# First attention of a two-layer block: output normalisation at the head of VectorE's next step, with TensorE's and VectorE's order of one step rearranged to match

## The chip, the cores and the metric

One core of a Trainium2 chip runs the whole program. The metric is device microseconds (us) of one execution; the median of three executions before the change is 2233.53 us. A profile of one further execution gives every instruction's start and duration. The engines are TensorE (PE, with its weight loads as PEld), VectorE (DVE), ScalarE (ACT), GpSimd (POOL) and SyncE (SP, which issues DMAs).

## What is computed

The program adds four layers to a residual stream of 4096 tokens by 256 features: a causal linear attention, a mixture of experts, a second attention (Nystroem) and the experts again. Only the first attention is touched by the change. Cut to that:

```python
def _feature_map(x):
    return jax.nn.elu(x) + 1.0
q = (x @ Wq.T + bq).reshape(b, t, H, DH).transpose(0, 2, 1, 3)   # k and v alike, H = 16, DH = 16
q = _feature_map(q)
k = _feature_map(k)
kv_cum = jnp.cumsum(jnp.einsum('bhtd,bhte->bhtde', k, v), axis=2)
numerator = jnp.einsum('bhtd,bhtde->bhte', q, kv_cum)
k_cum = jnp.cumsum(k, axis=2)
denominator = jnp.maximum(jnp.einsum('bhtd,bhtd->bht', q, k_cum), EPS)[..., None]
out = (numerator / denominator).transpose(0, 2, 1, 3).reshape(b, t, d)
return out @ Wo.T + bo
...
x = x + _L0_attn_a_ref(_layernorm(x, axis=-1), ...)
x = x + _L0_ffn_ref(_layernorm(x, axis=-1), ...)
```

The experts' router (logits, the two best of 16 experts, places in the experts' buffers) is worked out inside the attention's loop, as each token tile is finished.

## The kernel before

The 4096 tokens are 32 tiles of 128. `linear_attention` runs them through a pipeline: in step `it`, five stages work on tiles `it - LX` to `it - LE` (lags 0 to 5). Every engine has its own list of instructions for a step, written out by hand in `step`, and runs it strictly in that order; semaphores tie the lists together. `at_least(engine, semaphore, count)` makes the engine, and all that is queued behind on it, wait.

The names that matter, in words:

- **LX, layer norm**: VectorE's `variance` of `x` (three small operations and two tiny memsets), GpSimd's `rstd`, VectorE's `xln`.
- **LA, projections**: TensorE transposes `xln` into `b_t` and ScalarE copies it to `turned`; TensorE multiplies by `wqk` (called qk below, L413) and by `wv` (v, L460, into `b_v`); ScalarE makes `er`; VectorE makes `phi` (the feature map) and `vz` (v with its bias, L582); GpSimd makes `qm` from `phi`.
- **LB, attention of the tile**: TensorE's `scores` of half 0 and half 1 (L342, four matmuls each), VectorE's causal `mask` of each half into `sc` (L488), TensorE's `carried` (state of earlier tiles, L352), `heads` of each half (L362), `b_st` (the tile's sums, L436), and VectorE's `state` (L591, L592).
- **Output normalisation** of tile LB: VectorE's `den`, `rec` (a reciprocal of 128x256) and `oT` (L568 to L574), which need heads of half 1 to be done (`o_psum`).
- **LC**: TensorE multiplies `oT` by `wo` (y, L392, into `b_y`); VectorE adds `bias_o` and y to `x`, then takes the second layer norm (`variance`, GpSimd's `rstd2`, `xr`).
- **LD, LE**: TensorE transposes `xr` (L447), ScalarE copies it to `xrT`, TensorE makes the router's logits (L401).

`b_y`, `b_v`, `b_logits` and `b_counts` are the upper halves of the four PSUM banks whose lower halves hold the scores. So the lists keep TensorE from writing one half of such a bank while VectorE reads the other: v and y wait for masks and for `vz`, scores wait until `x` and the logits have been added.

For groups of eight tiles VectorE also runs the router's 32 small operations (`routing.vector`), one or two at each of the places `route(0)` to `route(11)` of a step, in four of every eight steps. A step without them is called plain below, one with them routed; there are 12 routed steps (three groups of four), after the first ten. In one routed step of each group TensorE also makes nine small matmuls (`routing.count`).

TensorE's list of a step before the change is: transposes of `xln` and `phi`, y, logits, scores 0, qk, carried, scores 1, heads 0, `b_st`, transposes of `xr`, heads 1, v. VectorE's is: mask 0, the two additions to `x`, the logits' bias, `variance` for LC, `variance` for LX, mask 1, `xln`, `xr`, `phi`, `den`, `rec`, `oT`, `vz`, `state`.

Of the kernel before, what the change touches and what calls it, by code (L numbers as in the profile page):

```python
# [10 lines left out]
ALU = mybir.AluOpType  # L11
# [6 lines left out]
DEN_EPS = 1e-6  # L18
# [94 lines left out]
def linear_attention(nc, core, x_in, wqkT, wvT, woT, bqk, bv, bo, rwT, rb):  # L113
# [10 lines left out]
    with ExitStack() as stack:  # L124
# [79 lines left out]
        with nc.Block() as block:  # L204
# [37 lines left out]
            def _(pool):  # L242
# [14 lines left out]
                def step(it, u, turn, live):  # L257
                    par = u % 2
                    if live(LC):
# [4 lines left out]
                    if live(LX):  # L264
                        i = it

                        at_least(pool, ln_chain, 3 * i + 3)
                        pool.tensor_tensor(rstd[:, par:par + 1], mv[:, par, 1:2], core.minus_half[:, :], ALU.pow).then_inc(ln_rstd, 1)
# [66 lines left out]
            def _(pe):  # L335
# [31 lines left out]
                def step(it, u, turn, live):  # L367
# [26 lines left out]
                    if live(LE):  # L394
                        i = it - LE
                        at_least(pe, xrT_ready, i + 1)
                        at_least(pe, logits_read, i)
                        if u == DONE + 2 and live(LE + GT + 1):
                            routing.count(pe, turn - 1, b_counts)
                        for k in range(KD):  # L400
                            ins = pe.matmul(b_logits, xrT[:, k, :], rw[:, k, :], start=(k == 0), stop=(k == KD - 1))  # L401
                        ins.then_inc(logits_psum, 1)
# [4 lines left out]
                    if live(LA):  # L407
# [7 lines left out]
                        ins.then_inc(qk_psum, 1)  # L415
                    if live(LB):
# [8 lines left out]
                        if live(LC):  # L425
                            at_least(pe, x_chain, 4 * (it - LC) + 1)
                        if live(LE):
                            at_least(pe, logits_read, it - LE + 1)
# [1384 lines left out]
```

## Time and profile before

| what | us |
|---|---|
| three runs | 2231.7, 2233.53, 2240.24 |
| profiled execution, its own time | 2236.69 |
| its span, first to last instruction | 2234.9 |
| from the first mask (27.40) to the last router logits (433.45) | 406.05 |

In the whole span TensorE is busy 1936.6 us (87%), VectorE 1214.7 (54%), ScalarE 793.9 (36%), GpSimd 828.9 (37%). The mean granted clock of TensorE is 0.934 of its full 2.4 GHz; the granted clock takes two levels, full and half (1.2 GHz). The first attention's loop is under a fifth of the span; the rest is the same program before and after. A step here is counted from one mask of half 0 to the next, as its first row in each step.

### The profile page before, as it was taken

How to read it: one execution, taken by the hardware profiler on the slowest of the kernel's cores; microseconds unless marked ns; L12 is line 12 of the kernel's file. 1: busy time of each engine (PE TensorE's matmuls, PEld its weight loads, DVE VectorE, ACT ScalarE, POOL GpSimd, SP SyncE). 2: the span in 40 equal slices, each digit the busy share in tenths (PEclk: the TensorE clock that was granted, in tenths of full speed). 3: DMA queues.
4: the chain of work that ended last, by engine and by line, in shares of the span. 5: the costliest groups of instructions: out<-in, count | busy, mean ns of one | idle time of the engine just before them, and what ended most of it. 6: DMA issues, size and time to landing. Idle time of an engine off the chain costs nothing. (4 is left out here: it accounts for less than half of the span.)

```text
span 2234.9 us, 46765 instructions
## 1 busy us (share of the span) xinstructions
PE 1936.6 (87%) x18632; PEld 1727.3 (77%) x18632; DVE 1214.7 (54%) x3068; ACT 793.9 (36%) x1393; POOL 828.9 (37%) x635
## 2 busy tenths in 40 slices
PE   5888887649999999948998988988982999999998
PEld 4666666439999999936866866866861999999997
DVE  4777777624444444415466567567572544445443
ACT  2222222134445554413323233232230544455443
POOL 2223333446655556611001211211203465555564
PEclk9999999769999999979999899899995899999999
DMA  9400011134444444350000000000101444444442
GB/s 367 196 12 23 33 40 35 51 114 128 110 106 123 108 127 127 63 149 1 2 1 20 24 17 20 21 21 20 41 10 55 135 128 100 114 119 114 127 115 24
DMA packets 108530, 175.61 MB, mean 79 GB/s; under 512 B 13776, under 2 KB 89040, under 8 KB 106320
## 3 DMA queue, kind: packets, MB, share of 16 engines
q1 hardware_dynamic: 79184, 135.32, 18.1%
q0 software_dynamic: 29184, 38.03, 8.8%
q8 instruction: 113, 1.85, 0.3%
q14 instruction: 49, 0.40, 0.1%
HBM read 104.31 MB, written 69.01 MB: 78 GB/s over the span
## 5 line engine op out<-in xcount | busy, mean ns | idle before, releaser
L955 PE MATMUL psum<-f_e_w_high,f_e_hT_high 128*128 128x256 f32 x640 | 182.6, 285 | 8.0 <-DVE f_e_y L1057 4.0
L955 PE MATMUL psum<-g_e_w_high,g_e_hT_high 128*128 128x256 f32 x640 | 182.6, 285 | 8.0 <-DVE g_e_y L1057 4.0
L984 ACT ACTIVATE f_e_h<-psum,expert_b 128x640 f32<-128x640 f32 x128 | 102.0, 797 | 242.9 <-PE psum L942 242.9
L984 ACT ACTIVATE g_e_h<-psum,expert_b 128x640 f32<-128x640 f32 x128 | 102.0, 797 | 241.5 <-PE psum L942 230.0
L956 PE MATMUL psum<-f_e_w_low,f_e_hT_high 128*128 128x256 f32 x640 | 179.2, 280 | 0.0
L956 PE MATMUL psum<-g_e_w_low,g_e_hT_high 128*128 128x256 f32 x640 | 179.1, 280 | 0.0
L957 PE MATMUL psum<-f_e_w_high,f_e_hT_low 128*128 128x256 f32 x640 | 179.1, 280 | 0.0
L957 PE MATMUL psum<-g_e_w_high,g_e_hT_low 128*128 128x256 f32 x640 | 179.0, 280 | 0.0
L940 PE MATMUL psum<-g_e_tokT_high,g_e_w_high 128*128 128x320 f32 x512 | 163.4, 319 | 1.5 <-issue 1.5
L940 PE MATMUL psum<-f_e_tokT_high,f_e_w_high 128*128 128x320 f32 x512 | 163.3, 319 | 1.5 <-DVE f_e_tokT_low L1015 1.5
L942 PE MATMUL psum<-g_e_tokT_high,g_e_w_low 128*128 128x320 f32 x512 | 159.4, 311 | 0.0
L942 PE MATMUL psum<-f_e_tokT_high,f_e_w_low 128*128 128x320 f32 x512 | 159.4, 311 | 0.0
L941 PE MATMUL psum<-g_e_tokT_low,g_e_w_high 128*128 128x320 f32 x512 | 159.2, 311 | 0.0
L941 PE MATMUL psum<-f_e_tokT_low,f_e_w_high 128*128 128x320 f32 x512 | 159.2, 311 | 0.0
L1045 DVE TENSOR_TENSOR f_e_hT_low<-f_e_h,f_e_hT_high 128x640 fp32r<-128x640 f32 x128 | 103.9, 822 | 91.0 <-ACT f_e_hT_high L988 88.9
L1045 DVE TENSOR_TENSOR g_e_hT_low<-g_e_h,g_e_hT_high 128x640 fp32r<-128x640 f32 x128 | 103.9, 822 | 89.1 <-ACT g_e_hT_high L988 87.0
L885 POOL TENSOR_TENSOR f_e_w_low<-expert_w,f_e_w_high 128x2048 fp32r<-128x2048 f32 x16 | 73.5, 4595 | 196.4 <-ACT f_e_w_high L994 196.4
L885 POOL TENSOR_TENSOR g_e_w_low<-expert_w,g_e_w_high 128x2048 fp32r<-128x2048 f32 x16 | 73.5, 4596 | 194.9 <-ACT g_e_w_high L994 194.9
L900 POOL DMA_INDIRECT x_middle<-f_e_y,f_e_row_at x80 | 127.1, 1588 | 37.4 <-issue 21.1
L900 POOL DMA_INDIRECT out<-g_e_y,g_e_row_at x80 | 127.1, 1588 | 37.3 <-issue 21.3
L955 PEld LDWEIGHTS psum<-f_e_w_high,f_e_hT_high 128*128 128x128 f32 x640 | 120.4, 188 | 14.5 <-DVE f_e_hT_low L1045 7.3
L955 PEld LDWEIGHTS psum<-g_e_w_high,g_e_hT_high 128*128 128x128 f32 x640 | 120.3, 188 | 14.6 <-DVE g_e_y L1057 7.3
(274 smaller groups left out, 5254.0 us busy)
## 6 DMA issues: line engine op xcount, KB each, us to landing
expert_w<-in_w SPq DMA_DIRECT2D x64, 1024.0 KB, 9.2
slots_dram<-a_zero SPq DMA_DIRECT2D x2, 10400.0 KB, 47.5
f_e_tok<-slots_dram SPq DMA_DIRECT2D x16, 650.0 KB, 10.5
g_e_tok<-slots_dram SPq DMA_DIRECT2D x16, 650.0 KB, 10.5
x_tokens_a<-in_x SPq DMA_DIRECT2D x4, 1024.0 KB, 9.8
x_middle<-x_tokens_a SPq DMA_DIRECT2D x8, 512.0 KB, 3.3
x_tokens_b<-x_middle SPq DMA_DIRECT2D x4, 1024.0 KB, 9.9
out<-x_tokens_b SPq DMA_DIRECT2D x8, 512.0 KB, 2.9
```

Source lines behind the costliest of these rows:

```text
L885: pool.tensor_tensor(w1_low[:, :, :], w1b[:, :, :], w1_high[:, :, :].bitcast(F32), ALU.subtract).then_inc(w1_split, 1)
L900: pool.indirect_dma_start(out=target[:, :], out_offset=bass.IndirectOffsetOnAxis(ap=row_at[:, v, t:t + 1], axis=0), in_=y[:, v, t, :], in_ ...
L940: pe.matmul(out, high, tokT_high[:, v, k, s], start=(k == 0), stop=False)
L941: pe.matmul(out, high, tokT_low[:, v, k, s], start=False, stop=False)
L942: ins = pe.matmul(out, low, tokT_high[:, v, k, s], start=False, stop=(k == KD - 1))
L955: pe.matmul(out, high, w2_high[:, v, c, :], start=(c == 0), stop=False)
L956: pe.matmul(out, high, w2_low[:, v, c, :], start=False, stop=False)
L957: ins = pe.matmul(out, low, w2_high[:, v, c, :], start=False, stop=(c == KF - 1))
L984: act.activation(h[:, c % RING, :].rearrange("p (a b) -> p a b", a=2), psum[:, 2 * (c % 2):2 * (c % 2) + 2, 0:HALF], ACT.Gelu, bias=b1b[:, ...
L1045: dve.tensor_tensor(hT_low[:, c, :], h[:, c % RING, :], hT_high[:, c, :].bitcast(F32), ALU.subtract).then_inc(h_split, 1)
```

## The change

VectorE takes `den`, `rec` and `oT` not at the end of the step in which the heads are made but at the head of the next one (the stage moves from LB to LC, so that y, which is in LC, stands in the same step as before). The rest of VectorE's list becomes: mask 0, `variance` for LX, the addition of `bias_o`, `vz`, `xln`, mask 1, the addition of y, the logits' bias, `variance` for LC, `phi`, `xr`, `state`. TensorE's list becomes: transposes, scores 0, qk, v, carried, y, logits, scores 1, heads 0, `b_st`, transposes of `xr`, heads 1. GpSimd makes `rstd` before `rstd2`. The router's places keep their numbers, but 5 and 6, 7 and 8, 9 and 10, and 11 and the next step's 0 now stand next to each other. No operation is added or left out.

TensorE's list:

```diff
-                    at_least(pe, s_ready, 2 * min(max(it - LB, 0), NT) if isinstance(it, int) else 2 * (it - LB))
-                    at_least(pe, v_ready, min(it - LA, NT) if isinstance(it, int) else it - LA)
-                    if live(LC):
-                        i, q = it - LC, (par + LC) % 2
-                        at_least(pe, o_ready, i + 1)
-                        at_least(pe, x_chain, 4 * (i - 1) + 1)
-                        for k in range(KD):
-                            ins = pe.matmul(b_y, oT[:, q, k, :], wo[:, k, :], start=(k == 0), stop=(k == KD - 1))
-                        ins.then_inc(y_psum, 1)
...
+                    at_least(pe, s_ready, 2 * min(it - LB, NT))
+                    at_least(pe, x_chain, 4 * min(it - 1 - LC, NT - 1) + 1)
+                    at_least(pe, logits_read, it - LE)
...
                     if live(LB):
                         i, q = it - LB, (par + LB) % 2
                         at_least(pe, qm_ready, i + 1)
...
+                        if live(LB):
+                            at_least(pe, s_ready, 2 * (it - LB) + 1)
+                        at_least(pe, v_ready, i)
+                        for k in range(KD):
+                            ins = pe.matmul(b_v, turned[:, par, 0, k, :], wv[:, k, :], start=(k == 0), stop=(k == KD - 1))
+                        ins.then_inc(v_psum, 1)
...
                         at_least(pe, s_ready, 2 * i + 1)
...
+                        at_least(pe, v_ready, min(it - LA + 1, NT))
+                    if live(LC):
+                        i, q = it - LC, (par + LC) % 2
+                        at_least(pe, o_ready, i + 1)
+                        for k in range(KD):
+                            ins = pe.matmul(b_y, oT[:, q, k, :], wo[:, k, :], start=(k == 0), stop=(k == KD - 1))
+                        ins.then_inc(y_psum, 1)
```

VectorE's list:

```diff
                 def step(it, u, turn, live):
                     par = u % 2
                     route(0, u, turn, live)
+                    if live(LC):
+                        i, q = it - LC, (par + LC) % 2
+                        dve.wait_ge(o_psum, i + 1)
+                        dve.tensor_scalar(den[:, :], b_o[:, 256:512], DEN_EPS, None, ALU.max).then_inc(o_chain, 1)
...
+                    route(1, u, turn, live)
                     if live(LB):
                         mask(it - LB, 0)
-                    route(1, u, turn, live)
+                    route(2, u, turn, live)
+                    if live(LX):
...
+                        variance(x[:, it, :], stats[:, par, :], mv[:, par, :], ln_chain, 3 * it)
+                    route(3, u, turn, live)
...
+                    if live(LC):
+                        dve.wait_ge(y_psum, it - LC + 1)
+                    if live(LE):
+                        dve.wait_ge(logits_psum, it - LE + 1)
+                    if live(LB):
+                        mask(it - LB, 1)
...
-                    if live(LB):
-                        i, q = it - LB, (par + LB) % 2
-                        at_least(dve, o_psum, i + 1)
-                        dve.tensor_scalar(den[:, :], b_o[:, 256:512], DEN_EPS, None, ALU.max).then_inc(o_chain, 1)
...
```

VectorE's list at the seam of two plain steps, first before the change: `a_phi` is the feature map of tile LA, `a_den`, `a_rec`, `a_oT` the normalisation, `a_sc` the mask of half 0 that opens the next step.

```order
L562 SCALAR_TENSOR_TENSOR a_phi<-a_er 128x512 [waits a_qm_ready,a_o_psum,a_er_ready]
L568 TENSOR_SCALAR a_den<-psum 128x256 [waits a_o_psum]
...
L570 RECIPROCAL a_rec<-a_den 128x256 [waits a_o_chain]
...
L574 TENSOR_TENSOR a_oT<-psum,a_rec 128x256 [waits a_y_psum,a_o_chain]
L582 TENSOR_TENSOR a_vz<-psum,a_bias_v 128x8x2x16 [waits a_o_psum,a_st_psum,a_v_psum]
L591 TENSOR_TENSOR a_state<-psum,const 128x2x32 [waits a_st_psum]
L592 TENSOR_TENSOR a_state<-psum,const 128x2x32
...
L488 TENSOR_TENSOR a_sc<-psum,const 128x1024 [waits a_o_psum,a_s_psum]
```

The normalisation stands here ahead of `vz` and `state`. The same seam in the changed kernel (whose line numbers differ a little) reads as follows, from `phi` of one step to the mask of half 0 of the next:

```order
L571 SCALAR_TENSOR_TENSOR a_phi<-a_er 128x512 [waits a_qm_ready,a_o_psum,a_er_ready]
L581 TENSOR_SCALAR a_xr<-x_tokens_a,a_mv,a_rstd 128x256 [waits xn_kept0,a_xrT_psum,a_r_rstd]
L590 TENSOR_TENSOR a_state<-psum,const 128x2x32 [waits a_st_psum]
L591 TENSOR_TENSOR a_state<-psum,const 128x2x32
L505 TENSOR_SCALAR a_den<-psum 128x256 [waits a_o_psum]
...
L507 RECIPROCAL a_rec<-a_den 128x256 [waits a_o_chain]
...
L511 TENSOR_TENSOR a_oT<-psum,a_rec 128x256 [waits a_y_psum,a_o_chain]
...
L484 TENSOR_TENSOR a_sc<-psum,const 128x1024 [waits a_o_psum,a_s_psum]
```

The normalisation still stands between `phi` and the next mask of half 0, but `vz` no longer stands behind it; `xr` and `state` stand ahead of it.

TensorE's list from the transposes on in a plain step, before the change: `a_oT` with `a_wo` is y, `a_xrT` with `a_rw` the logits, `a_qm` with `a_phi` scores, `a_turned` with `a_wqk` qk.

```order
L382 MATMUL psum<-const,a_phi 128x128 [waits a_phi_ready]
L382 MATMUL psum<-const,a_phi 128x128
L392 MATMUL psum<-a_wo,a_oT 128x256 [waits a_o_ready,a_x_chain,a_v_ready,a_s_ready]
L392 MATMUL psum<-a_wo,a_oT 128x256
L401 MATMUL psum<-a_rw,a_xrT 128x16 [waits a_logits_read,a_xrT_ready]
L401 MATMUL psum<-a_rw,a_xrT 128x16
L342 MATMUL psum<-a_qm,a_phi 128x256 [waits a_qm_ready]
...
L413 MATMUL psum<-a_turned,a_wqk 128x128 [waits a_er_ready,a_turned_ready]
...
L352 MATMUL psum<-a_phi,a_state 32x128 [waits a_st_ready,a_o_ready]
```

The y matmuls stand here right behind the transposes. In the changed kernel, where `a_wv` with `a_turned` is v, the list is:

```order
L382 MATMUL psum<-const,a_phi 128x128 [waits a_phi_ready]
L382 MATMUL psum<-const,a_phi 128x128
L342 MATMUL psum<-a_qm,a_phi 128x256 [waits a_logits_read,a_qm_ready,a_x_chain,a_s_ready]
...
L401 MATMUL psum<-a_turned,a_wqk 128x128 [waits a_er_ready,a_turned_ready]
...
L408 MATMUL psum<-a_wv,a_turned 128x256 [waits a_v_ready,a_s_ready]
...
L352 MATMUL psum<-a_phi,a_state 32x128 [waits a_st_ready,a_o_ready]
...
L424 MATMUL psum<-a_wo,a_oT 128x256 [waits a_o_ready,a_v_ready,a_s_ready]
```

The y matmuls moved from ahead of scores 0 to behind carried; v moved from the end of the step to behind qk, where it now waits for mask 0 of the same step (`a_s_ready`); scores 0 now follow the transposes at once and wait for `qm`.

## Rows read from the trace of the kernel before

**Rows 1.** Waits of the first attention, 27 to 434 us: total, times, longest.

```profile
PE psum L392 <- DVE a_vz L582: 57.6, 31, 2.6
```

**Rows 2.** Timeline of VectorE, one plain step: start, duration, instruction, idle before.

```profile
134.51 1.23 DVE L488 TENSOR_TENSOR a_sc<-psum,const 128x1024 f32<-128x1024 f32 x1 [2.08 <-PE psum L342]
135.65 0.41 DVE L511 TENSOR_TENSOR x_tokens_a<-x_tokens_a,a_bias_o 128x256 f32 x1
136.17 0.42 DVE L514 TENSOR_TENSOR x_tokens_a<-x_tokens_a,psum 128x256 f32 x1
...
137.30 0.15 DVE L482 TENSOR_SCALAR a_mv<-a_mv 128x1 f32<-128x1 f32 x1
...
137.43 0.43 DVE L477 BATCH_NORM_STATS2 a_stats<-x_tokens_a 128x6 f32 x1
...
138.28 1.23 DVE L488 TENSOR_TENSOR a_sc<-psum,const 128x1024 f32<-128x1024 f32 x1
...
139.74 0.41 DVE L553 TENSOR_SCALAR a_xr<-x_tokens_a,a_mv,a_rstd 128x256 f32 x1
140.06 0.68 DVE L562 SCALAR_TENSOR_TENSOR a_phi<-a_er 128x512 f32<-128x512 f32 x1
140.73 0.42 DVE L568 TENSOR_SCALAR a_den<-psum 128x256 f32<-128x256 f32 x1
...
142.97 0.42 DVE L574 TENSOR_TENSOR a_oT<-psum,a_rec 128x256 f32<-128x256 f32 x1
143.31 0.42 DVE L582 TENSOR_TENSOR a_vz<-psum,a_bias_v 128x256 f32<-128x256 f32 x1
...
143.78 0.22 DVE L592 TENSOR_TENSOR a_state<-psum,const 128x64 f32<-128x64 f32 x1
```

**Rows 3.** Timeline of TensorE over the same step.

```profile
134.29 2.05 PE L413 MATMUL psum<-a_turned,a_wqk 128*128 128x128 f32 x16
136.27 1.08 PE L352 MATMUL psum<-a_phi,a_state 32*32 32x128 f32 x32
137.28 0.71 PE L342 MATMUL psum<-a_qm,a_phi 32*128 32x256 f32 x8
...
140.59 1.13 PE L460 MATMUL psum<-a_wv,a_turned 128*128 128x256 f32 x4
141.56 0.38 PE L377 MATMUL psum<-const,a_xln 128*128 128x128 f32 x2
141.78 0.38 PE L382 MATMUL psum<-const,a_phi 128*128 128x128 f32 x2
143.83 1.10 PE L392 MATMUL psum<-a_wo,a_oT 128*128 128x256 f32 x4 [1.67 <-DVE a_vz L582]
144.77 0.51 PE L401 MATMUL psum<-a_rw,a_xrT 128*128 128x16 f32 x4
145.21 0.71 PE L342 MATMUL psum<-a_qm,a_phi 32*128 32x256 f32 x8
```

**Rows 4.** Timeline of GpSimd, the same step: qm, two halves.

```profile
140.82 1.18 POOL L276 TENSOR_TENSOR a_qm<-a_phi,const 128x256 f32<-128x256 f32 x2 [1.93 <-DVE a_phi L562]
```

**Rows 5.** Windows of two plain steps: length, busy by engine, PEclk, DMA share, GB/s.

```profile
110.09:122.97 12.88, 11.21 (x164) 9.24 (x165) 9.18 (x25) 3.16 (x10) 2.62 (x5) 0.90 0.01 2
...
134.51:146.07 11.56, 9.89 (x163) 7.93 (x163) 9.14 (x24) 3.16 (x10) 2.62 (x5) 1.00 0.01 1
```

**Rows 6.** Windows of the 19 plain steps (27.40:146.07, 201.81:249.75, 303.30:351.73, 405.61:417.63).

```profile
sum 227.06, PE 192.34 PEld 153.41 DVE 170.40 ACT 59.07 POOL 66.68; mean PE 48.09 PEld 38.35 DVE 42.60 ACT 14.77 POOL 16.67
```

**Rows 7.** Windows of the 12 routed steps (146.07:201.81, 249.75:303.30, 351.73:405.61).

```profile
sum 163.17, PE 132.88 PEld 106.48 DVE 125.11 ACT 38.20 POOL 50.14; mean PE 44.29 PEld 35.49 DVE 41.70 ACT 12.73 POOL 16.71
```

**Rows 8.** Windows, four routed steps at PEclk 1.00, one of each kind.

```profile
sum 52.03, PE 41.02 PEld 32.81 DVE 41.67 ACT 12.73 POOL 16.66; mean PE 10.26 PEld 8.20 DVE 10.42 ACT 3.18 POOL 4.16
```

**Rows 9.** Timeline of VectorE: two router operations back to back.

```profile
433.77 0.29 DVE L668 TENSOR_TENSOR a_r_eq<-a_r_logits,a_r_top 128x128 f32<-128x128 f32 x1
434.10 0.29 DVE L671 SCALAR_TENSOR_TENSOR a_r_key<-a_r_eq,const 128x128 f32<-128x128 f32 x1
```

More of the change, by code:

```diff
@@ L424, in step @@
                         at_least(pe, s_ready, 2 * i + 1)
[L425 to L428, printed above, removed]
-                        if u == DONE + 2 and live(LE + GT + 1):
-                            routing.wait_counts_taken(pe, turn - 1)
+                        at_least(pe, v_ready, min(it - LA + 1, NT))
[6 more added lines that the diff above has]
+                    if live(LE):
+                        i = it - LE
+                        at_least(pe, xrT_ready, i + 1)
+                        if u == DONE + 2 and live(LE + GT + 1):
+                            routing.count(pe, turn - 1, b_counts)
+                        for k in range(KD):
+                            ins = pe.matmul(b_logits, xrT[:, k, :], rw[:, k, :], start=(k == 0), stop=(k == KD - 1))
+                        ins.then_inc(logits_psum, 1)
+                    if live(LB):
+                        i, q = it - LB, (par + LB) % 2
                         scores(i, q, 1)
@@ L452, in step @@
                         heads(u, q, 1).then_inc(o_psum, 1)
-                    if live(LA):
-                        i, q = it - LA, (par + LA) % 2
-                        if not live(LB):
-                            if live(LC):
-                                at_least(pe, x_chain, 4 * (it - LC) + 1)
-                        at_least(pe, v_ready, i)
-                        for k in range(KD):
-                            ins = pe.matmul(b_v, turned[:, par, 0, k, :], wv[:, k, :], start=(k == 0), stop=(k == KD - 1))
-                        ins.then_inc(v_psum, 1)
                 pipeline(pe, NT, LE, GT, step, loop=False)
@@ new lines, in step @@
+                    if live(LE):
+                        dve.wait_ge(logits_psum, it - LE + 1)
+                    if live(LB):
+                        mask(it - LB, 1)
+                    if live(LC):
+                        i = it - LC
+                        dve.wait_ge(biased, i + 1)
+                        dve.tensor_tensor(x[:, i, :], x[:, i, :], b_y, ALU.add).then_inc(x_chain, 1)
+                    if live(LE):
+                        dve.tensor_tensor(routing.logits[:, (u - LE) % GT, :], b_logits, bias_r[:, :], ALU.add).then_inc(logits_read, 1)
@@ new lines, in step @@
+                    if u == DONE + 2 and live(LE + GT + 1):
+                        for n in routing.TAKE_COUNTS:
+                            routing.vector(dve, turn - 1, n, b_counts)
+                    if u == DONE and live(LE + GT - 1):
+                        dve.wait_ge(logits_read, GT * turn)
+                    route(4, u, turn, live)
+                    if live(LC):
+                        i, q = it - LC, (par + LC) % 2
+                        dve.wait_ge(x_chain, 4 * i + 1)
+                        variance(x[:, i, :], stats2[:, q, :], mv2[:, q, :], x_chain, 4 * i + 1)
```

105 lines of the change are left out of this document (38 added, 67 removed).

## The prediction

> **What bounds the kernel now.** I read the waits of the first attention first, since nothing outside it is touched. There the largest wait of TensorE is y (L392) for `vz` of VectorE: 57.6 us in 31 steps, 1.86 us a step [rows 1]. Then I read one plain step on both engines, at the full clock level, to see what closes the circle. On VectorE mask 0 starts at 134.51 and `vz` at 143.31 [rows 2], 8.80 us without a gap. `vz` takes 0.42, TensorE starts y 0.10 later, at 143.83; the logits follow at 144.77 and scores 0 at 145.21 [rows 3]; the next mask 0 starts at 146.07 [rows 5], 0.86 after its scores. 8.80 + 0.42 + 0.10 + 0.94 + 0.44 + 0.86 = 11.56, the length of the step [rows 5]. So a step is a ring through both engines: VectorE's nine operations from mask to `vz`, then three groups of TensorE while VectorE is idle (2.08 us before the mask [rows 2]). TensorE's own work is 11.56 less its stall ahead of y (from about 142.00, 0.22 after the last transposes began at 141.78, to 143.83 [rows 3], 1.83), 9.73 us. A change can give up to 1.8 us a step, or nothing, as it makes the ring shorter or only another one.
>
> Two more things stand in the windows. The step from 110.09 took 12.88 us at a mean granted clock of 0.90, against 11.56 at 1.00 [rows 5]: a spell at the half level (1.2 GHz) costs about 1.3 us. The 19 plain steps took 227.06 us [rows 6]; 19 x 11.56 = 219.6, so 7.4 us of them are such spells. The 12 routed steps took 163.17 us [rows 7], 54.39 for a group of four; one of each kind at the full level make 52.03 [rows 8]. So a group holds 52.03 - 46.24 = 5.79 us of routing and 2.36 of half-level clock.
>
> **The change part by part.** The rings after the change follow from the two lists and the same rows.
>
> The first ring goes through VectorE's seam. From mask 0 to v: the mask lasts 1.23 [rows 2], and TensorE sees it 0.10 later (as `vz` to y above): 1.33. From v to carried 0.97 (140.59 to 141.56), carried to y 1.01 (136.27 to 137.28), y to logits 0.94, logits to scores 1 0.44 [rows 3]: 3.36. Scores 1 to mask 1: 0.86. Mask 1 to the addition of y 1.14 (134.51 to 135.65), from there to the end of `variance` 1.13 (136.17 to 137.30), to `phi` 0.13 (137.30 to 137.43): 2.40 [rows 2]. `phi` 0.67, `xr` 0.32, `state` twice 0.13 (the two follow `vz` at 0.34 and 0.13: 143.31 to 143.78), `den` and `rec` 2.24 (140.73 to 142.97), `oT` 0.34, and mask 0 again: 3.83 [rows 2]. Sum 1.33 + 3.36 + 0.86 + 2.40 + 3.83 = **11.78 us**, 0.22 more than before.
>
> The second ring leaves at `phi` through GpSimd: `phi` 0.68, `qm` 1.18 and about 0.1 on either side [rows 2, 4], then scores 0 0.65, qk 1.98 (134.29 to 136.27 [rows 3]), then v to `phi` as above (3.36 + 0.86 + 2.40). Sum 2.06 + 0.65 + 1.98 + 6.62 = 11.31. It is shorter, so the first ring sets the pace: scores 0 will be done half a microsecond before VectorE comes to mask 0.
>
> What goes and what comes, then. The wait of y for `vz` goes: `vz` is ready 1.72 after v starts (1.13 + 0.07 for v, 0.42 + 0.10 for `vz`), y comes at 1.98. In its place TensorE waits in three places: for `phi` between its two transposes (0.5: heads 1 end 6.67 after v starts, as 3.36 + 3.31, the 3.31 from scores 1 at 137.28 to v at 140.59 [rows 3]; with 0.22 of `xln` 6.89, `phi` is seen at 7.40), for `qm` ahead of scores 0 (1.0), and for mask 0 ahead of v (0.5). They come to 2.05, the stall of before and the 0.22. Behind v is queued everything, so the last wait moves y, the logits and mask 1.
>
> The two waits of VectorE for y and the logits ahead of mask 1 cost nothing: both end before scores 1, for which that mask waits anyway. `variance` for LX and `bias_o` lie between mask 0 and `vz`, 1.14 + 0.98 + about 0.35 = 2.47 after the mask, when v's result is due at 2.53; without that cover they would cost their 1.3. GpSimd's exchange of `rstd` and `rstd2` costs nothing; it sat idle 1.93 before `qm` [rows 4]. SyncE's stores of `x` start later in the step, and nothing waits for them before the loop ends. GpSimd's scatters stay behind `qm` and `xr`'s copy.
>
> Clock in the plain steps. Before, the level fell, in some of the steps, after a stall that kept TensorE 1.67 us without a matmul, and stayed full in the others [rows 3, 5]. After, the longest single stall is 1.0 and work of 0.2 to 0.4 lies ahead of it. No row shows such a pattern; the two bounds are no spells (0) and those of before (7.4 us). I take none, since it is nearer to the steps of before that kept the full level. The Trainium skill ("TensorE: Matmul & The Clock Gate", the section on psum-queue depth-cycling) speaks against that: a TensorE that idles briefly but often between groups of matmuls keeps changing its level. By it the plain steps would keep their 7.4 us or more, and the sum below would be at least 11.2 instead of 3.8. Plain steps: 19 x 11.78 = 223.8, against 227.06: **-3.2 us**, bounds -3.2 and +4.2.
>
> Routed steps. Before, two of a group's operations at place 11 and two at place 0 were hidden behind VectorE's wait for scores 0; now they stand in the ring, four operations of 0.2 to 0.33 (a large one that waits for the one ahead takes 434.10 - 433.77 = 0.33 [rows 9]): +0.9. Operations that now stand back to back cannot hide the wait for the one ahead: of ten such pairs, four are large at 0.13 each (0.33 against the 0.2 that 5.79 us make for each of some 30 operations, an estimate), the rest about 0.1: +1.1. Those at places 2 and 3 now stand ahead of `vz` and partly in the shadow of v: -0.5. So routing is 5.8 + 0.9 + 1.1 - 0.5 = 7.3 a group; bounds 5.8 (as before) and 9.0 (all of it in the ring, and each alone at 0.33). The half-level clock there: routing ahead of `phi` and behind it lengthens the waits for `phi` and mask 0 to 1.5 to 2 us, as long as the stalls after which the level fell before; I take the 2.4 of before, bounds 1 and 5. A group: 4 x 11.78 + 7.3 + 2.4 = 56.8 against 54.39; three groups **+7.2 us**, bounds (53.9 and 61.1) -1.5 and +20.
>
> Sum: -3.2 + 7.2 = +4.0 us. The profiled execution's own time was 2236.69, its span 2234.9, so 2240.7 on its scale; it was 3.2 above the median of the three runs, 2233.53, and on that scale the forecast is **2237 us**, a change of +0.2%. A measurement of this kernel tells some 0.5%, 11 us, from no change.
>
> **The rivals.**
>
> *The seam is no bound* (faster). If `xr`, `state`, `den`, `rec` and `oT` take 0.5 less than their rows, mask 0 is ready when its scores are, v does not wait, and the second ring of 11.31 rules: 19 x 11.31 = 214.9 (-12.2), and routing behind `phi` gets cover: 4 x 11.31 + 5.8 + 2.4 = 53.4, three groups -2.9. Together -15: 2218. Decided by whether TensorE waits for mask 0 ahead of v. For it speaks that the two rings are only 0.47 apart; against it that the seam is pitches of one engine that change little (mask 1.23, reciprocal chain 2.24).
>
> *The clock falls more often* (slower). Three stalls in place of one bring the half level into plain steps, as often as before (7.4 us) and twice as often in the routed ones (3 x 2.4 = 7.1): 4.0 + 14.5 = +18.5, 2252. Decided by the granted clock of plain steps: below 0.96 as a mean it holds. The rule of the skill named above would give this. For it: TensorE's idle time per step grows by 0.22. Against: no stall of a plain step is as long as those before.
>
> *Nothing is won because y was not the bound* is excluded by [rows 1, 5], where the ring adds up.
>
> **How the numbers follow.** Chances: forecast 0.58, seam no bound 0.17, clock 0.25. The forecast's own range, from the bounds with not all of them at one end, is 2226 to 2248. The two rivals reach 2218 and 2252; the range 2220 to 2253 leaves out some 0.2. Faster by over 0.5% (below 2222) is most of the first rival and a little of the forecast, 0.15; slower (above 2245) is most of the second and a little of the forecast, 0.23; between them 0.62.
>
> **What would show it.** In plain steps of the changed kernel at clock 1.00: mask 0 to mask 0 in 11.8; y no longer waiting for `vz`; scores 0 waiting for `qm` about 1.0; v waiting for mask 0 about 0.5; VectorE idle some 2.3 ahead of mask 1. The three groups of routed steps should take 56 to 58 each, with the clock below 1.00 in some of them, and the plain steps near 1.00. The forecast is wrong if plain steps take under 11.4 or over 12.1, or if groups leave 54 to 60.

## The result and the profile after

The changed kernel takes 2285.35 us (median of four runs, 2268.31 to 2290.3) against 2236.89 for the kernel before on the same chip: a ratio of 1.0213, 95% interval 1.0157 to 1.0268. It is slower by some 48 us where 2237 us, within 0.5% of before, was forecast. The profiled execution took 2284.19 us, its span is 2282.4, the mean granted clock 0.925 (0.934 before).

First the waits of TensorE in the first attention of the changed kernel (what waits, for what, us in total, times, longest). They answer to [rows 1].

```profile
PE psum L342 <- POOL a_qm L276: 36.0, 32, 1.3
PE psum L408 <- DVE a_sc L484: 24.2, 18, 4.1
PE psum L382 <- DVE a_phi L571: 15.5, 30, 1.4
...
PE psum L424 <- DVE a_vz L531: 2.2, 3, 0.7
```

The wait of y (now L424) for `vz` is gone, 57.6 us before and 2.2 now. In its place stand three others, at the places that were forecast: scores 0 for `qm`, v for mask 0 and the transposes for `phi`. Their longest single wait, 4.1 us, is longer than any that was forecast.

Windows tell how much of the loss lies in the loop. The first two rows are two steps of the changed kernel, at the full clock level and below it; the next two groups are the 19 plain and the 12 routed steps ([rows 5] to [rows 7] have the same of before; the column behind the length is busy time by engine, then the granted clock).

```profile
116.20:128.77 12.57, 10.36 (x164) 7.86 (x164) 9.45 (x26) 3.16 (x10) 3.23 (x5) 1.00 0.01 2
103.05:116.20 13.15, 11.65 (x167) 9.22 (x167) 9.41 (x26) 3.16 (x10) 3.23 (x5) 0.91 0.01 2
...
27.79:154.31 126.52, 107.97 (x1545) 84.14 (x1546) 91.54 (x230) 30.82 (x98) 30.46 (x48) 0.92 0.45 185
214.96:268.76 53.80, 45.12 (x613) 34.76 (x614) 37.57 (x98) 10.46 (x32) 20.48 (x28) 0.88 0.08 27
329.53:382.42 52.89, 44.22 (x613) 34.22 (x614) 37.62 (x97) 10.46 (x32) 20.47 (x28) 0.90 0.08 28
...
sum 245.98, PE 205.30 PEld 158.93 DVE 175.08 ACT 54.42 POOL 75.81; mean PE 51.32 PEld 39.73 DVE 43.77 ACT 13.60 POOL 18.95
...
154.31:214.96 60.65, 48.43 (x666) 37.51 (x665) 44.55 (x132) 14.91 (x49) 13.83 (x22) 0.89 0.05 15
268.76:329.53 60.77, 45.73 (x662) 34.40 (x661) 44.56 (x132) 14.91 (x49) 20.45 (x29) 0.94 0.09 32
382.42:441.22 58.80, 47.07 (x662) 35.55 (x661) 44.52 (x133) 13.00 (x42) 20.05 (x29) 0.91 0.09 30
sum 180.22, PE 141.23 PEld 107.45 DVE 133.63 ACT 42.81 POOL 54.33; mean PE 47.08 PEld 35.82 DVE 44.54 ACT 14.27 POOL 18.11
```

A plain step with the clock at full level takes 12.57 us; it took 11.56 before, and 11.78 was forecast. The plain steps together take 245.98 (227.06 before, 223.8 forecast), the routed ones 180.22 (163.17 and 170.4). So the 31 steps lost 18.9 + 17.1 = 36.0 us of the 47.5 between the two profiled executions. The last steps up to the first load of the experts' tokens lost another 5.1 (54.46 us from the last first-half mask before, 59.54 after), and the start of the first step 0.4. The remaining 6.1 lie in the part of the program that is the same: over the eleven profiles of this study it took 1755.1 to 1770.1 us, whatever the kernel, so 6 us there say nothing. A profile shows one execution and not the median one: below, it is the fastest of those measured for `xr` behind `oT`, for the changed kernel's list written out, for `phi` ahead of `xr` and for `qm` ahead of `rstd2`, and the slowest for the last experiment.

Where do the 0.79 us above the forecast come from in a plain step? The timeline of VectorE over one step at the full level (start, duration, instruction, idle time before and what ended it) answers to [rows 2]:

```profile
111.61 0.69 DVE L571 SCALAR_TENSOR_TENSOR a_phi<-a_er 128x512 f32<-128x512 f32 x1
112.75 0.69 DVE L581 TENSOR_SCALAR a_xr<-x_tokens_a,a_mv,a_rstd 128x256 f32 x1 [0.44 <-POOL a_rstd L268]
113.36 0.21 DVE L590 TENSOR_TENSOR a_state<-psum,const 128x64 f32<-128x64 f32 x1
...
113.63 0.41 DVE L505 TENSOR_SCALAR a_den<-psum 128x256 f32<-128x256 f32 x1
...
115.85 0.42 DVE L511 TENSOR_TENSOR a_oT<-psum,a_rec 128x256 f32<-128x256 f32 x1
116.20 1.22 DVE L484 TENSOR_TENSOR a_sc<-psum,const 128x1024 f32<-128x1024 f32 x1
...
121.80 1.23 DVE L484 TENSOR_TENSOR a_sc<-psum,const 128x1024 f32<-128x1024 f32 x1 [2.38 <-PE psum L342]
...
124.18 0.69 DVE L571 SCALAR_TENSOR_TENSOR a_phi<-a_er 128x512 f32<-128x512 f32 x1
```

The same moments on GpSimd, which answer to [rows 4]:

```profile
111.73 0.98 POOL L268 TENSOR_TENSOR a_rstd<-a_mv,minus_half 128x1 f32<-128x1 f32 x1 [5.92 <-DVE a_mv L478]
112.68 1.23 POOL L276 TENSOR_TENSOR a_qm<-a_phi,const 128x256 f32<-128x256 f32 x2
```

In the kernel before, all 32 `rstd2` have these durations (shortest, median and longest, in ns):

```profile
L263 POOL TENSOR_TENSOR a_rstd<-a_mv,minus_half x32: 547/566/581, 42.1 to 429.8; 128x1 f32<-128x1 f32 x32
```

And on TensorE, which answer to [rows 3]:

```profile
114.05 0.71 PE L342 MATMUL psum<-a_qm,a_phi 32*128 32x256 f32 x8 [1.26 <-POOL a_qm L276]
...
117.47 1.13 PE L408 MATMUL psum<-a_wv,a_turned 128*128 128x256 f32 x4 [0.72 <-DVE a_sc L484]
...
120.94 0.71 PE L342 MATMUL psum<-a_qm,a_phi 32*128 32x256 f32 x8
```

Going round the forecast's first ring: mask 0 to v 1.27 (1.33 forecast), v to scores 1 3.47 (3.36), scores 1 to mask 1 0.86 (0.86), mask 1 to `phi` 2.38 (2.40), `phi` to mask 0 116.20 - 111.61 = 4.59 (3.83). Four of the five terms are right within 0.11 and the last, `phi` to mask 0, is 0.76 too short. In it, `phi` to `state` takes 1.75 instead of 0.99. GpSimd's `rstd2`, one number a partition, takes 0.98 us beside `phi`; before the change the median of that instruction was 0.57. VectorE therefore waits 0.44 us for it. Then `xr` runs beside `qm` and takes 0.69 instead of 0.41 [rows 2]. 0.44 + 0.28 are 0.72 of the 0.76. The forecast's second ring grew too: from `phi` to scores 0 the forecast had 0.68 + 1.18 + 0.2 = 2.06, and it takes 2.44 here, since `rstd2` also stands ahead of `qm`.

One more place shows in the waits of VectorE: `a_den` waits twice for nothing that the profile names ("issue"), 4.2 us in all. VectorE's list runs as a loop whose body holds eight steps; at the turn of the loop (VectorE, then TensorE):

```profile
211.95 0.42 DVE L505 TENSOR_SCALAR a_den<-psum 128x256 f32<-128x256 f32 x1 [2.01 <-issue]
...
```

```profile
216.23 2.08 PE L408 MATMUL psum<-a_wv,a_turned 128*128 128x256 f32 x4 [4.10 <-DVE a_sc L484]
```

Since the first operation of the loop's body is now the normalisation, the turn stands in the ring, and v waits 4.10 us for mask 0. It then runs in 2.08 instead of 1.13, the half level of the clock, and this plain step takes 15.07 us at a mean clock of 0.73. Behind the other turn v waits 4.08, and the step takes 14.16. Before the change the first operation was mask 0, which waited for TensorE anyway: at the same turn (201.81) it waited 2.30 us for its scores, hardly more than the 2.08 of a plain step [rows 2].

### The profile page after: what moved, and what is told of

The parts are those of the page before. It is cut to its first block and busy times, and to the rows that moved or that the text cites. A ratio compares the mean times of both kernels' runs of the same rounds, so it can differ in the third digit from the quotient of the medians.

```text
span 2282.4 us, 46763 instructions
## 1 busy us (share of the span) xinstructions
PE 1971.5 (86%) x18632; PEld 1743.3 (76%) x18632; DVE 1226.9 (54%) x3068; ACT 793.8 (35%) x1393; POOL 845.6 (37%) x635
```

## The experiments

All ratios are against the kernel before on the same chip, with 95% intervals. A "loop" below is the time from the first to the last mask of half 0 in the profile: 390.2 us before, 426.2 after the change.

### xr moved away from GpSimd's work

`xr` goes to the place right behind `xln`, for the tile one step older, so that nothing of GpSimd runs beside it (its copy on GpSimd moves too). Everything else is the changed kernel.

```diff
+                    if live(LD):
+                        i, q = it - LD, (par + LD) % 2
+                        at_least(dve, r_rstd, i + 1)
+
+                        at_least(dve, xrT_psum, i - 1)
+                        at_least(dve, xr_kept, i - 1)
+                        dve.tensor_scalar(xr[:, q, :], x[:, i, :], mv2[:, q, 0:1], rstd2[:, q:q + 1],
+                                          ALU.subtract, ALU.mult).then_inc(xr_ready, 1)
                     if live(LC):
                         dve.wait_ge(y_psum, it - LC + 1)
...
-                    if live(LC):
-                        i, q = it - LC, (par + LC) % 2
-                        at_least(dve, r_rstd, i + 1)
...
```

> The changed kernel with xr taken out of the seam: VectorE makes it one step later, after xln, in its idle time ahead of mask 1; GpSimd's copy of xr moves with it. Theory A (GpSimd beside VectorE: rstd2 takes 0.97 instead of 0.55 us beside phi, so xr waits 0.45 for it, and xr itself takes 0.69 instead of 0.41 beside qm): the whole 1.1 us from phi's end to state goes out of the ring, plain steps at the full clock level fall from 12.57 to about 11.5 to 11.7 us, the kernel by 25 to 35 us, to about 2255. Rival B (xr costs only its 0.32 and the rest of the loss is the half-level clock after three stalls): plain steps at the full level stay near 12.25 and the kernel gains at most 10 us.

Measured: 2257.32 us (ten runs), ratio 1.006 [1.0027, 1.0093]; loop 408.4. A plain step at the full level, v in it, and VectorE's operations:

```profile
111.75:123.29 11.54, 10.10 (x164) 7.79 (x163) 9.04 (x25) 3.15 (x10) 3.24 (x5) 1.00 0.01 2
```

```profile
113.23 1.03 PE L408 MATMUL psum<-a_wv,a_turned 128*128 128x256 f32 x4
```

```profile
119.84 0.69 DVE L579 SCALAR_TENSOR_TENSOR a_phi<-a_er 128x512 f32<-128x512 f32 x1
120.45 0.22 DVE L590 TENSOR_TENSOR a_state<-psum,const 128x64 f32<-128x64 f32 x1
...
126.50 0.41 DVE L546 TENSOR_SCALAR a_xr<-x_tokens_a,a_mv,a_rstd 128x256 f32 x1
```

`xr` takes 0.41 again, `state` follows `phi` at 0.61, and the step is back at 11.54. One operation of VectorE, moved, takes the loss from 2.1% to 0.6%. It is not all of the loss: loop and total remain above those of before. Nor is 11.54 the ring of before again, close as it is to 11.56: v starts 113.23 - 111.75 = 1.48 behind mask 0, where it starts 1.27 behind when it has waited for it, so the seam no longer sets the pace here. What is left is the forecast's second ring, through `qm`, put at 11.31; `phi` to scores 0 takes 2.39 in it instead of 2.06.

### xr behind oT: the forecast's own ring

The preceding experiment also takes `xr` out of the seam, so its ring is shorter than the one that was forecast. Here the same block stands between `oT` and mask 0, so the seam has every operation that the forecast counted, but `xr` is not beside `qm` and does not wait for `rstd2`.

```diff
                         at_least(dve, y_psum, i - 1)
                         dve.tensor_tensor(oT[:, q, :, :].rearrange("p k t -> p (k t)"), b_o[:, 0:256], rec[:, :], ALU.mult).then_inc(o_ready, 1)
+                    if live(LD):
+                        i, q = it - LD, (par + LD) % 2
+                        at_least(dve, r_rstd, i + 1)
...
                     route(1, u, turn, live)
                     if live(LB):
                         mask(it - LB, 0)
```

> The changed kernel with xr left in the seam, but behind oT, right ahead of mask 0, when GpSimd's rstd2 and qm are over; the copy of xr moves with it. No work is taken off VectorE's ring. Theory A: xr takes 0.41 again and waits for nothing, so plain steps at the full level fall by 0.45 + 0.28, from 12.57 to about 11.8 us, the kernel by 20 to 25 us. Rival B: xr costs the same wherever it stands in the seam, plain steps stay at 12.5 and the kernel within 6 us of the changed one.

Measured: 2268.47 us (four runs), ratio 1.0154 [1.0101, 1.0206]; loop 406.9. VectorE's seam, then GpSimd's `rstd2` of the same step, then the sum of the 19 plain steps:

```profile
118.97 0.69 DVE L579 SCALAR_TENSOR_TENSOR a_phi<-a_er 128x512 f32<-128x512 f32 x1
119.58 0.22 DVE L590 TENSOR_TENSOR a_state<-psum,const 128x64 f32<-128x64 f32 x1
...
122.41 0.40 DVE L518 TENSOR_SCALAR a_xr<-x_tokens_a,a_mv,a_rstd 128x256 f32 x1
122.73 1.22 DVE L484 TENSOR_TENSOR a_sc<-psum,const 128x1024 f32<-128x1024 f32 x1
```

```profile
119.09 0.97 POOL L272 TENSOR_TENSOR a_rstd<-a_mv,minus_half 128x1 f32<-128x1 f32 x1 [6.42 <-DVE a_mv L478]
```

```profile
sum 226.80, PE 192.78 PEld 145.56 DVE 169.15 ACT 55.85 POOL 73.26; mean PE 48.19 PEld 36.39 DVE 42.29 ACT 13.96 POOL 18.32
```

`phi` to mask 0 takes 122.73 - 118.97 = 3.76, against 3.83 forecast; plain steps take 11.76, against 11.78, and 14 of the 19 ran at 1.00. `rstd2` is as slow as in the changed kernel, 0.97, but nothing in the seam waits for it. v starts 1.27 behind mask 0 again, with hardly a wait, since the ring through `qm` is as long here. So the first ring was added up rightly, and what was missing from it is GpSimd. The totals do not show the step's gain as clearly: the expected 20 to 25 us came out as 17 between the two medians and 0.6% (13 us) between the two ratios, whose intervals overlap. It also says something of the clock: scores 0 wait 1.21 us for `qm` in each of these steps, the transposes 0.23, and the level stayed full in most. Of the 3.4 us that the plain steps took above 19 x 11.76, 3.2 lie in the two steps behind the loop's turns (13.38 each).

The routed steps did not get better (180.1). Their time by kind can be read from four steps of the two experiments that ran at the full level (the first two of the kernel above, the others of this one):

```profile
366.14:381.01 14.87, 11.74 (x177) 9.24 (x175) 12.09 (x35) 4.22 (x15) 5.91 (x9) 1.00 0.10 37
411.07:424.22 13.15, 11.19 (x170) 8.51 (x168) 10.68 (x37) 3.15 (x10) 4.56 (x7) 1.00 0.03 12
```

```profile
379.85:392.21 12.36, 9.23 (x154) 6.73 (x153) 9.79 (x28) 3.16 (x10) 4.11 (x6) 1.00 0.01 2
392.21:407.79 15.58, 12.25 (x183) 9.52 (x182) 11.87 (x37) 4.20 (x15) 5.76 (x8) 1.00 0.21 70
```

Less the plain step of the same kernel they are 3.3, 1.6, 0.6 and 3.8: some 9.3 us of routing a group, where 7.3 was forecast and 9.0 was the upper bound. In the changed kernel itself three of the four kinds ran at the full level:

```profile
382.42:397.38 14.96, 10.92 (x167) 8.23 (x166) 12.01 (x35) 4.42 (x15) 5.54 (x8) 1.00 0.08 30
283.72:296.44 12.72, 10.05 (x161) 7.51 (x161) 9.86 (x28) 3.16 (x10) 4.56 (x7) 1.00 0.03 9
296.44:311.96 15.52, 11.53 (x176) 8.75 (x175) 11.79 (x37) 4.14 (x15) 5.40 (x8) 1.00 0.17 57
```

### The kernel before with phi ahead of xr

The other direction: in the kernel before, `xr` and `phi` change places, so that `xr` runs beside `qm` as after the change.

```diff
-                    if live(LC):
-                        i, q = it - LC, (par + LC) % 2
-                        at_least(dve, r_rstd, i + 1)
...
-                        dve.tensor_scalar(xr[:, q, :], x[:, i, :], mv2[:, q, 0:1], rstd2[:, q:q + 1],
-                                          ALU.subtract, ALU.mult).then_inc(xr_ready, 1)
-                    route(8, u, turn, live)
...
                         dve.scalar_tensor_tensor(phi[:, q, :, :], er[:, q, 0, :, :], 1.0, er[:, q, 1, :, :],
                                                  ALU.min, ALU.add).then_inc(phi_ready, 1)
+                    route(8, u, turn, live)
+                    if live(LC):
+                        i, q = it - LC, (par + LC) % 2
+                        at_least(dve, r_rstd, i + 1)
...
```

> The kernel before with phi and xr exchanged, so that xr stands beside GpSimd's qm there too and nothing else changes. Theory A: xr takes 0.69 instead of 0.41 us, plain steps at the full level grow from 11.56 to about 11.85, the kernel by some 6 to 10 us. Rival B: 11.56 stays, no change beyond 4 us.

Measured: 2253.45 us (six runs), ratio 1.0071 [1.0035, 1.0106]; loop 404.4. The plain steps missed the expectation: at the full level they kept 11.56. VectorE, then GpSimd, in a plain step:

```profile
114.83 0.68 DVE L553 SCALAR_TENSOR_TENSOR a_phi<-a_er 128x512 f32<-128x512 f32 x1
115.43 0.40 DVE L562 TENSOR_SCALAR a_xr<-x_tokens_a,a_mv,a_rstd 128x256 f32 x1
```

```profile
115.59 1.29 POOL L276 TENSOR_TENSOR a_qm<-a_phi,const 128x256 f32<-128x256 f32 x2 [1.61 <-DVE a_phi L553]
```

`rstd2` had long been made here, so `xr` started 0.16 us ahead of `qm`, kept its 0.40, and it was `qm` that grew, from 1.18 to 1.29 [rows 4]. In the changed kernel `qm` started 0.07 ahead of `xr`, and `xr` grew. In these rows the one that starts first keeps its time. In three of the 12 routed steps, where a router operation stands between `phi` and `xr`, `xr` took 0.72. The routed steps together rose from 163.2 to 173.8, far more than three times 0.3; their mean clock fell from 0.93 to 0.88, and no run shows why. So the total, 11.6 us above before where 6 to 10 were expected, came out near the expectation and not for its reason.

### The loop's turn

The changed kernel with VectorE's list written out in full; the only edit is `loop=False`:

```diff
-                pipeline(dve, NT, LE, GT, step)
+                pipeline(dve, NT, LE, GT, step, loop=False)
```

> The changed kernel with VectorE's steps all written out instead of a loop over groups of eight. Theory: the two idle times of 2.0 us ahead of den at the loop's turns vanish, and the half-level clock that followed them, 5 to 10 us together. Rival: what VectorE waits for there is the fetch of instructions as such, so code that is written out waits as much or more, and the time stays within 4 us or rises.

Measured: 2279.44 us (four runs), ratio 1.0196 [1.0148, 1.0243]; loop 424.0. The wait of `den` for "issue" is gone, and the two steps with the turn fell from 16.79 and 17.57 to 15.19 and 13.84, routed steps together from 180.2 to 177.8. But the plain steps came out at 246.2, as before the edit, and the intervals of the two totals overlap. The edit has a price of its own:

```profile
105.30:118.05 12.75, 10.27 (x164) 7.77 (x163) 9.36 (x24) 3.15 (x10) 3.17 (x5) 1.00 0.01 3
```

Written out, a plain step at the full level takes 12.75 instead of 12.57: mask 1 starts 1.03 us behind scores 1, against 0.86 in the steps that ran as a loop. Over the 24 steps of the loop that is some 4 us, an estimate from these two rows. So the wait is shown, and it goes when the list is written out. What it costs by itself is not shown: the loop's time fell by 2.2 us in spite of those 4, and the clock differs between the two executions.

The control, the same edit in the kernel before, where the turn falls into a wait:

> The kernel before with VectorE's steps all written out instead of a loop: the control for the same edit on the changed kernel, whose two idle times of 2.0 us ahead of den went away with it. Theory: before the change the loop's turn fell into VectorE's wait for scores 0, 2.1 us long, which hid it; the time stays within 5 us of before. Rival: the loop's turn cost the kernel before as much, and it gains 5 to 10 us too.

Measured: 2241.79 us (ten runs), ratio 0.9995 [0.9963, 1.0026]; loop 389.1. There the edit costs and gains nothing that can be told from none.

Both remedies together, `xr` behind `xln` and no loop:

> The changed kernel with both edits: xr one step later in VectorE's idle time, and VectorE's steps written out. Theory: the two losses are apart, so the loop from the first mask to the last takes 6 us less than the 408.4 with xr moved alone, and the two routed steps that took over 16 us at the loop's turns take 13 to 14. Rival: the turns' idle time only ran ahead of another wait, and the loop stays at 406 to 410.

Measured: 2253.0 us (ten runs), ratio 1.0066 [1.0034, 1.0097]; loop 406.4. The loop fell by 2.0 us where 6 were expected, which is what the rival said. The routed steps fell from 177.0 to 171.4, but the plain steps rose from 231.4 to 235.0: written out, a plain step at the full level takes 11.71 instead of 11.54, and ten of the 19 have a granted clock of 0.90 or below, against eight. That is no gain that can be told from none.

### GpSimd makes qm ahead of rstd2

With `xr` gone from the seam, nobody needs `rstd2` before the next step, so in the preceding kernel GpSimd's `rstd2` goes behind the two halves of `qm`.

```diff
-                    if live(LC):
-                        i, q = it - LC, (par + LC) % 2
-
-                        at_least(pool, x_chain, 4 * i + 4)
-                        pool.tensor_tensor(rstd2[:, q:q + 1], mv2[:, q, 1:2], core.minus_half[:, :], ALU.pow).then_inc(r_rstd, 1)
...
+                        at_least(pool, x_chain, 4 * i + 4)
+                        pool.tensor_tensor(rstd2[:, q:q + 1], mv2[:, q, 1:2], core.minus_half[:, :], ALU.pow).then_inc(r_rstd, 1)
```

> The kernel with both edits, and GpSimd making qm ahead of rstd2. Theory: with xr out of the seam the ring through qm sets TensorE's pace together with VectorE's seam; qm no longer stands behind an rstd2 of 0.97 us, starts 0.3 earlier, and plain steps at the full level go from 11.54 to about 11.3 to 11.45, the kernel by 3 to 8 us. Rival: the seam of VectorE alone sets the pace, and nothing changes beyond 3 us.

Measured: 2243.77 us (ten runs), ratio 1.0021 [0.9995, 1.0047]; loop 390.7. The wait of scores 0 for `qm` in the preceding kernel, and in this one; then the sums of the plain steps, in the same order:

```profile
PE psum L342 <- POOL a_qm L280: 34.8, 32, 1.2
```

```profile
PE psum L342 <- POOL a_qm L275: 28.6, 32, 1.0
```

```profile
sum 235.03, PE 198.10 PEld 153.18 DVE 167.60 ACT 58.90 POOL 74.70; mean PE 49.52 PEld 38.30 DVE 41.90 ACT 14.73 POOL 18.68
```

```profile
sum 221.54, PE 189.63 PEld 144.55 DVE 167.53 ACT 58.90 POOL 66.24; mean PE 47.41 PEld 36.14 DVE 41.88 ACT 14.72 POOL 16.56
```

The step at full level is the same in both (11.61 to 11.71, and 11.60). Nearly all of the 13.5 us is the clock: in the preceding kernel ten of the 19 plain steps have a granted clock of 0.90 or below, here 14 of 19 keep 0.99 or more. These are two profiled executions; over all ten of each kernel the mean granted clock of the span is 0.930 and 0.933, and the medians are 9.2 us apart. The gain is larger than the 3 to 8 us expected, and its mechanism is not the shorter ring that was expected, since the step at the full level kept its length. With it the order of the change is level with the kernel before.

### The router's operations in VectorE's idle time

VectorE still idles ahead of mask 1 in each step, 73.7 us in 31 waits or 2.4 us each, and the router's operations stand in the seam. In the preceding kernel they move into that idle time, in four blocks at one place, behind `xr` and ahead of mask 1, one step later; the twelve places go. The trace shows blocks of 8, 5, 8 and 12 instructions (the last is 10 entries of the router's list, one of them three instructions). Nothing is left out; the last group is routed behind the loop, and GpSimd's scatters start a step later.

```diff
-                def route(k, u, turn, live):
+                def route(u, turn, live):
...
+                    if u == DONE + 1 and live(LE + GT):
+                        dve.wait_ge(logits_read, GT * turn)
+                        for n in routing.CHOOSE[:8]:
+                            routing.vector(dve, turn - 1, n)
...
-                    route(0, u, turn, live)
...
+                    route(u, turn, live)
                     if live(LC):
                         dve.wait_ge(y_psum, it - LC + 1)
...
-                    route(11, u, turn, live)
```

> The kernel with the three edits, and the router's operations taken out of VectorE's seam: they run in blocks of 8, 5, 8 and 10 in VectorE's idle time ahead of mask 1 of four steps, one step later than before (the counts stay where they are). Theory: what is left of the loss is routing that stands in the ring, 8 to 9 us for a group of four steps; in the idle time of 2 us it costs 2 to 3, so the three groups together take some 18 us less, about 150, and the kernel ends below before, near 2225. Rival: the blocks are longer than the idle time and back to back cost 0.33 each, so groups stay within 6 us of those with routing in the seam.

Measured: 2218.2 us (ten runs), ratio 0.9925 [0.9891, 0.9958]; loop 369.4. VectorE with the block of eight, and the sum of the 12 steps that were routed before:

```profile
183.33 0.29 DVE L680 TENSOR_TENSOR a_r_eq<-a_r_hot,a_r_key 128x128 f32<-128x128 f32 x1
...
185.25 0.17 DVE L692 TENSOR_TENSOR a_r_where<-a_r_where,a_r_kept 128x16 f32<-128x16 f32 x1
185.69 1.23 DVE L484 TENSOR_TENSOR a_sc<-psum,const 128x1024 f32<-128x1024 f32 x1 [0.27 <-PE psum L342]
```

```profile
sum 147.09, PE 127.49 PEld 97.25 DVE 124.55 ACT 38.20 POOL 49.38; mean PE 42.50 PEld 32.42 DVE 41.52 ACT 12.73 POOL 16.46
```

Of the idle time 0.27 us is left in this step: the block lies in it. The 12 steps take 147.1 instead of 169.2; since the blocks came a step later, the 12 steps that hold them now are others, and take 148.5 (12 plain steps would take 139.2). This kernel beats both the changed kernel and the one before. Is that owed to the order of the change? The kernel before also idles some 2.1 us, ahead of mask 0 [rows 2]. The same blocks, put there:

> The kernel before, in its own order of both engines, with VectorE's steps written out and the router's operations in blocks of 8, 5, 8 and 10 at the end of four steps, where VectorE waits 2.1 us for scores 0. Theory: the last gain came from where the router's operations stand and not from the order that the change brought; plain steps stay at 11.56, groups of four routed steps fall from 54.4 to about 49, the loop from 390 to about 375, and the kernel to some 0.6% below before. Rival: the gain needs the changed order, since before the change the idle time is the very wait that TensorE's y, logits and scores end, and blocks there delay mask 0; then the loop stays at 385 to 395.

Measured: 2219.57 us (six runs), ratio 0.992 [0.9889, 0.9952]; loop 372.5, the 12 steps 148.3. So the gain is that of the router's new place. The order of the change, mended, is as fast as the order of before and no faster.

## Why the prediction was wrong

**The ring of before was right**: 11.56 is the sum of its rows and the length of its step. The 11.54 with `xr` moved is another ring, through `qm`, and its nearness to 11.56 is chance.

**The wait of y for `vz`** went, and three waits came in its place, as forecast. Their sizes in the step above are 0.24 for `phi` at the transposes (0.5 forecast), 1.26 for `qm` (1.0) and 0.72 for mask 0 (0.5); the last two are longer because GpSimd's `rstd2` stands ahead of `qm` and holds up `xr`.

**The first ring** failed in one term, 3.83, and there in the step "GpSimd's exchange of `rstd` and `rstd2` costs nothing; it sat idle 1.93 before `qm`". GpSimd was idle before the change, but the new list of VectorE has `variance` for LC right ahead of `phi`, so that `rstd2` comes between it and both `qm` and `xr`. I took `xr` at 0.32 behind `phi` from rows where no GpSimd instruction ran beside it. What it measured is 4.59, or 12.57 a plain step: 19 x 0.79 = 15.0 us. The same step made the second ring too short: `phi` to scores 0 measured 2.44 instead of 2.06, and 2.10 once `rstd2` stood behind `qm`. Both directions are shown for the first ring: with `xr` elsewhere the ring is the forecast's (11.76), and `xr` and `qm` beside each other lengthen the one that starts second.

The Trainium skill has the rule that I missed ("SBUF — State Buffer", the section "Who interferes with whom"): an operation of VectorE with two inputs in SBUF, or one in the modes that `tensor_scalar` can enter, shares a pair of ports with GpSimd, and the order in which they start decides who is held. The rows agree on who is held: `rstd2` (0.98 against 0.57) started 0.12 behind `phi`, `xr` (0.69 against 0.41) 0.07 behind `qm`, `qm` (1.29 against 1.18) 0.16 behind `xr`. The page says that the second is held for the whole of the first; `xr` lost only 0.28 beside a `qm` of 1.23 that is two operations, so no row here shows that full length.

**The clock in the plain steps** was taken at no spells. It fell: 245.98 - 19 x 12.57 = 7.2 us, with a granted clock of 0.88 to 0.92 in the three long windows. Of these, 2.5 and 1.6 lie in the two steps behind the turns of VectorE's loop (15.07 and 14.16), where v waited over 4 us. The stalls of the plain step alone do not explain the rest. With stalls of 0.23 and 1.21 (`xr` behind `oT`) the plain steps lost 226.8 - 19 x 11.76 = 3.4 us; with the same two stalls and the same loop (`xr` behind `xln`) they lost 231.4 - 19 x 11.54 = 12.2; with 0.40 and 1.21 (`xr` behind `xln`, no loop) they lost 12.5, 235.0 less 19 steps of 11.71; with 0.40 and 0.92 (`qm` first) they lost 1.1, 221.5 less 19 steps of 11.60. Shortening the wait for `qm` helped, from the third to the fourth; why the first kept its level with the same waits as the second stays open, and each of these is one execution. By the rule of the Trainium skill that the forecast weighed ("TensorE: Matmul & The Clock Gate", the section on psum-queue depth-cycling) many short stalls make the level change: the changed kernel agrees with its 7.2 us, but two kernels that keep two of its three stalls in each step lost 3.4 and 1.1, so it does not decide it here. (Where the forecast weighs that rule it gives 11.2 instead of 3.8 for its sum; its own terms make 11.4 instead of 4.0.)

**The routed steps** were put at 56.8 a group and took 60.65, 60.77 and 58.80, together 9.8 us more than forecast. The turn of VectorE's loop, which the forecast did not consider, stands in the first two: their last steps were 2.6 and 3.4 longer than the third's (16.79 and 17.57 against 14.16), 6.0 together. Apart from that the four kinds take 14.96, 12.72, 15.52 and 14.16, the first three at the full level and the last at 0.91: 57.4 a group, where the forecast has 4 x 11.78 + 7.3 = 54.4 without spells, or 8.8 for three groups; the 12.72 holds the same wait for `rstd2` as a plain step. Against these stand the spells, put at 7.2 for three groups: the other steps below the full level (15.62 and 14.15) add only 2.1. 6.0 + 8.8 + 2.1 - 7.2 = 9.7, all but 0.1 of the miss. So the routing was put too low, 7.3 instead of the 9.3 of the experiments, beyond its upper bound; which of the assumed covers failed, the back-to-back pairs or the seam, no run tells.

**The end of the attention** (5.1 us) was in no term. All of it lies ahead of the last router logits, which start 15.20 us behind the last mask of half 0 before the change and 20.46 after. The granted clock was 0.53 from 453 to 463, and 0.59 over the 20 us behind that mask, against 0.67 before. Two kernels of the changed order with 0.67 there (`xr` behind `xln`, `xr` behind `oT`) took 56.15 and 56.41 us to the first load, against 54.46 before and 59.54 here. So some 2 us seem to go with the order and 3 with the clock; no run took them apart.

Together: 15.0 + 7.2 + 9.8 + 5.1 + 0.4 + 6.1 = 43.6 us, which but for rounding is the distance from the 2240.7 forecast on the scale of the profiled execution to its 2284.19.

**The rivals.** "The seam is no bound" fell: v does wait for mask 0, 0.72 in the plain step above. "The clock falls more often" came true by its own sign, a mean below 0.96 in plain steps (0.91), but that sign decides nothing: the kernel before has 0.93 to 0.96 there, 0.95 as a mean. Its price for the plain steps, 7.4, is near the 7.2 measured, by luck in part, since 4.1 of them follow the loop's turns. It priced the spells alone (2252), and they are less than half of what was lost in the plain steps. The condition under which the forecast was to be wrong, plain steps over 12.1, is what happened. No rival had GpSimd in it, and so the range ended at 2253.

## What to carry to other kernels

When instructions move on one engine, list what runs beside each of them on the other engines after the move, and take a duration only from a row with that neighbour; idle time of the neighbour before the change is no cover for it after. Look at which instruction comes first in a loop's body: the turn is free while that instruction waits anyway, and on the path when it does not; but writing the loop out can cost as much, as the 0.17 us a step did here. And look for idle time that the change leaves or makes: here the router's operations, put there, took 0.8% off the time of before, in either order of the engines' lists.

## What the runs showed of the hardware

A GpSimd operation on one number a partition took 0.98 us when it started 0.12 us behind VectorE's 128x512 `phi`, and 0.57 in the order of before (0.55 behind `qm`); a VectorE `tensor_scalar` of 128x256 took 0.69 behind the start of GpSimd's `qm` and 0.41 alone or ahead of it. A turn of VectorE's loop left it without an instruction for 2.0 to 2.6 us (2.01 in the row above, 2.57 with `xr` behind `xln`). With the loop written out, mask 1 started 1.03 us behind scores 1 instead of 0.86. And plain steps with the same stall of 1.21 us ahead of scores 0 kept the clock's full level in 14 of 19 in one kernel (`xr` behind `oT`) and were at 0.90 or below in ten of 19 in another (`xr` behind `xln`, no loop).
